# A macaron block (FFN, state-space mixer, FFN) on one core: calls in another order around the second and third tile and in the last two tiles

**Profiler page.** How to read it: one execution, slowest core, us unless ns; L and a number is a source line. 1 busy time by engine, 2 the same in 40 slices (tenths; PEclk the granted TensorE clock), 3 DMA queues, 4 the chain that set the end, 5 groups by cost and what they waited for, 6 DMA issues and landing times. The chain is left out here.

```text
span 511.3 us, 7826 instructions
## 1 busy us (share of the span) xinstructions
PE 486.6 (95%) x2643; PEld 285.3 (56%) x2643; DVE 382.5 (75%) x799; ACT 310.5 (61%) x540; POOL 233.3 (46%) x220
## 2 busy tenths in 40 slices
PE   3878999989999999999999999999999999999996
PEld 2446435634576465745484466646484557634865
DVE  4889987796867877696968887696968594868462
ACT  5384864376746876386746865587729763567042
POOL 1242156327281628346562828254652736154233
PEclk9899999989999999999999999999999999999999
DMA  8700000041015300730044201520052002100101
GB/s 285 212 4 3 2 0 3 0 112 15 1 24 144 42 3 9 126 74 3 2 82 85 43 3 22 144 43 3 3 116 40 12 1 33 52 2 0 44 1 44
DMA packets 53818, 23.44 MB, mean 46 GB/s; under 512 B 41728, under 2 KB 52992, under 8 KB 53760
## 3 DMA queue, kind: packets, MB, share of 16 engines
q1 hardware_dynamic: 52944, 21.84, 19.2%
q10 hardware_dynamic: 816, 0.79, 0.5%
HBM read 8.99 MB, written 4.19 MB: 26 GB/s over the span
## 5 line engine op out<-in xcount | busy, mean ns | idle before, releaser
L498 POOL TENSOR_TENSOR hl<-h,hh 128x512 f16<-128x512 f32 x90 | 110.2, 1237 | 98.3 <-ACT hh L727 97.8
L1122 DVE SCALAR_TENSOR_TENSOR xc<-xi,cw,xc 128x512 f32<-128x512 f32 x96 | 80.4, 847 | 7.9 <-ACT xi L745 7.3
L1100 DVE SCALAR_TENSOR_TENSOR h<-sg,hsm,q 128x512 f32<-128x512 f32 x90 | 66.1, 741 | 14.6 <-POOL hl L498 8.1
L515 POOL TENSOR_TENSOR xcl<-xc,xch 128x512 f16<-128x512 f32 x32 | 41.5, 1305 | 61.5 <-ACT xch L752 61.5
L719 ACT ACTIVATE sg<-q 128x512 f32<-128x512 f32 x90 | 53.1, 592 | 25.1 <-PE q L1755 22.0
L727 ACT ACTIVATE hh<-h 128x512 f16<-128x512 f32 x90 | 55.6, 627 | 19.9 <-DVE h L1100 18.4
L1108 DVE SCALAR_TENSOR_TENSOR x<-dp,x 128x512 f32<-128x512 f32 x48 | 33.1, 689 | 41.5 <-PE dp L1755 41.4
L1755 PE MATMUL q<-xt_Bnext,wih 128*128 128x512 f16 x224 | 59.2, 379 | 0.3 <-DVE xt_Bnext L1056 0.2
L1755 PE MATMUL dp<-wo,yu 128*128 128x256 f32 x256 | 56.7, 379 | 0.0
L1755 PE MATMUL dp<-wd,hh 128*128 128x256 bf16 x384 | 52.7, 273 | 1.5 <-ACT hh L727 1.0
L1755 PE MATMUL dp<-wd,hl 128*128 128x256 bf16 x384 | 52.7, 273 | 0.6 <-issue 0.6
(11 more groups left out here) (203 smaller groups left out, 797.9 us busy)
## 6 DMA issues: line engine op xcount, KB each, us to landing
x<-in_L_attn_x_dram SPq DMA_DIRECT2D x8, 512.0 KB, 4.4
out_dram<-x SPq DMA_DIRECT2D x16, 256.0 KB, 2.5
xc<-in_L_attn_in_proj_w_dram SPq DMA_DIRECT2D x1, 1024.0 KB, 11.2
hl<-in_L_ffn_w_up_dram ACTq DMA_DIRECT2D x3, 256.0 KB, 6.3
hh<-in_L_ffn_w_gate_dram SPq DMA_DIRECT2D x3, 256.0 KB, 7.0
hh<-in_L_ffn_w_down_dram SPq DMA_DIRECT2D x1, 768.0 KB, 8.4
yu<-n_L_attn_out_proj_w_dram SPq DMA_DIRECT2D x1, 512.0 KB, 5.5
yu<-in_L_attn_x_proj_w_dram SPq DMA_DIRECT2D x1, 256.0 KB, 11.8
```

The source lines that it names most:

```text
L498: pool.tensor_tensor(HL[g.hid(k)][:, c, :], H[:, j, :], HH[g.hid(k)][:, c, :], ALU.subtract)\
L515: pool.tensor_tensor(XCL[:, m, :], XC[g.b][:, m, :], XCH[:, m, :], ALU.subtract)\
L1100: dve.scalar_tensor_tensor(out=H[:, first % 3, :], in0=SG[:, first % 2, :], scalar=HSM[:, c:c + 1], in1=q[bank][:, :], op0=ALU.mult, op1=A ...
L1122: dve.scalar_tensor_tensor(out=XC[s][:, m, :], in0=XI[s][:, m, k:k + TILE], scalar=CW[:, m, k:k + 1], in1=XC[s][:, m, :], op0=ALU.mult, op ...
```

**Old kernel.**

- time, median of 3 runs: 510.67 us (510.43 to 512.41)
- profiled execution, its own time: 513.12 us
- its span in the profile: 511.3 us
- TensorE matmul (PE) busy: 486.6 us, 95%
- VectorE (DVE) busy: 382.5 us, 75%
- ScalarE (ACT) busy: 310.5 us, 61%
- GpSimd (POOL) busy: 233.3 us, 46%
- mean granted TensorE clock: 0.993

**Computes.**

```python
x = x + 0.5 * ffn(layernorm(x), w_gate, w_up, w_down)
x = x + mixer(layernorm(x), ...)
x = x + 0.5 * ffn(layernorm(x), w_gate, w_up, w_down)

def ffn(x):                                # hidden width 768
    return (silu(x @ w_gate.T) * (x @ w_up.T)) @ w_down.T

def mixer(x):                              # inner width 512, state width 128
    x_in, z = split(x @ in_proj_w.T)
    xc = causal_depthwise_conv(x_in, conv_w, 4 taps) + conv_b
    dt_r, Bm, _ = split(xc @ x_proj_w.T)
    delta = clip(softplus(dt_r @ dt_proj_w.T + dt_proj_b), 0.001, 0.1)
    A = -exp(A_log)
    A_bar = exp(delta * A)
    B_bar = (A_bar - 1) / A * Bm
    hs = scan(h = A_bar * h + B_bar)       # along the sequence
    y = hs @ C_proj_w.T + xc * D
    return (y * silu(z)) @ out_proj_w.T
```

**Change tried.** It moves calls within the lists of the engines and adds or drops no instruction. On VectorE, `stats` and `variance_tile` of the third tile's first norm (`first`, "A") go from behind `stats(first, "C")` to a place ahead of `residual(start, "A", 0)`, and `halo(start)` goes behind the next `stats`. In the last two tiles, TensorE's list FINAL has `iz0` behind `ix2` and `cp0` ahead of `up5`; ScalarE's list has `conv_high`, `gate` and the last tile's `gate_half` and `hidden_high_half` in another order; VectorE's list has `normalize` of the last two tiles at other places.

```diff
@@ -89,11 +89,11 @@
          ("down10", "A", 0), ("down11", "A", 0), ("out00", "B", 0), ("out01", "B", 0), ("out10", "B", 0),
          ("turn0", "Bnext", 0), ("turn1", "Bnext", 0), ("out11", "B", 0))
 
-FINAL = (("ix0", "B", 7), ("ix1", "B", 7), ("iz0", "B", 7), ("ix2", "B", 7), ("iz1", "B", 7), ("ix3", "B", 7),
+FINAL = (("ix0", "B", 7), ("ix1", "B", 7), ("ix2", "B", 7), ("iz0", "B", 7), ("iz1", "B", 7), ("ix3", "B", 7),
          ("turn0", "C", 7), ("turn1", "C", 7), ("iz2", "B", 7), ("iz3", "B", 7), ("gate0", "C", 7), ("up0", "C", 7),
          ("gate1", "C", 7), ("up1", "C", 7), ("spin", "13", 7), ("xp0", "B", 7), ("spin", "3", 7), ("xd0", "B", 7),
          ("xp1", "B", 7), ("spin", "2", 7), ("gate2", "C", 7), ("up2", "C", 7), ("gate3", "C", 7), ("up3", "C", 7),
-         ("gate4", "C", 7), ("up4", "C", 7), ("gate5", "C", 7), ("up5", "C", 7), ("cp0", "B", 7), ("cp1", "B", 7),
+         ("gate4", "C", 7), ("up4", "C", 7), ("gate5", "C", 7), ("cp0", "B", 7), ("up5", "C", 7), ("cp1", "B", 7),
          ("cp2", "B", 7), ("down00", "C", 7), ("down01", "C", 7), ("cp3", "B", 7), ("down10", "C", 7),
          ("down11", "C", 7), ("out00", "B", 7), ("out01", "B", 7), ("out10", "B", 7), ("out11", "B", 7),
          ("spin", "9", 8), ("turn0", "C", 8), ("spin", "5", 8), ("gate00", "C", 8), ("up00", "C", 8),
@@ -940,13 +940,15 @@
             conv_in(late, (2,))
             silu_z(late, (1,))
             conv_begin(late, (3,))
+            conv_high(late, (0,))
             norm_hi(late, "C", (0, 1))
             silu_z(late, (2,))
             conv_in(late, (3,))
-            conv_high(late, (0,))
             silu_z(late, (3,))
-            conv_high(late, (1, 2))
-            gate(late, "C", (0, 1))
+            conv_high(late, (1,))
+            gate(late, "C", (0,))
+            conv_high(late, (2,))
+            gate(late, "C", (1,))
             hidden_high(late, "C", (0,))
             act.preload_act_table_set("natural_log_exp_and_others")
             conv_high(late, (3,))
@@ -979,10 +981,10 @@
             hidden_high_half(last, 0, (5,))
             gate_half(last, 1, (0,))
             gate_half(last, 1, (1,))
+            gate_half(last, 1, (2,))
             hidden_high_half(last, 1, (0,))
+            gate_half(last, 1, (3,))
             hidden_high_half(last, 1, (1,))
-            gate_half(last, 1, (2,))
-            gate_half(last, 1, (3,))
             hidden_high_half(last, 1, (2,))
             gate_half(last, 1, (4,))
             hidden_high_half(last, 1, (3,))
@@ -1553,9 +1555,11 @@
             skip_y(start, (0, 1))
             carry(start)
             skip_y(start, (2,))
-            halo(start)
+            stats(first, "A", (0, 1, 2, 3))
+            variance_tile(first, "A")
             residual(start, "A", 0)
             stats(start, "Bnext", (0, 1))
+            halo(start)
             skip_y(start, (3,))
             residual(start, "A", 1)
             stats(start, "Bnext", (2, 3))
@@ -1564,8 +1568,6 @@
             residual(start, "B", 0)
             normalize(start, "Bnext", (2, 3))
             stats(first, "C", (0, 1))
-            stats(first, "A", (0, 1, 2, 3))
-            variance_tile(first, "A")
             variance(first, "C", (0,))
             norm_lo(start, "Bnext", (0, 1))
             split_lo(first, "A", (0, 1))
@@ -1574,14 +1576,13 @@
             residual(Half(6), "B", 1)
             stats(late, "C", (2, 3))
             variance(late, "C", (1,))
-            normalize(late, "C", (0,))
+            normalize(late, "C", (0, 1))
             conv(late, 0, (2,))
-            normalize(late, "C", (1,))
             conv(late, 0, (1,))
             normalize(late, "C", (2,))
             conv(late, 0, (0,))
+            normalize(late, "C", (3,))
             conv(late, 1, (2,))
-            normalize(late, "C", (3,))
             conv(late, 1, (1,))
             conv(late, 1, (0,))
             conv(late, 2, (2,))
@@ -1614,9 +1615,9 @@
             stats(last, "C", (2, 3))
             normalize(last, "C", (0, 1))
             variance(last, "C", (1,))
-            normalize(last, "C", (2,))
             norm_lo_half(last, 0)
             hidden_half(last, 0, (0,))
+            normalize(last, "C", (2,))
             hidden_half(last, 0, (1,))
             hidden_half(last, 0, (2,))
             normalize(last, "C", (3,))
```

**Outcome.** Run time stayed within half a per cent, down by 0.22%.

| | before | after |
|---|---|---|
| time, median of 20 runs | 510.87 us (510.37 to 512.71) | 509.86 us (509.28 to 511.83) |
| ratio after / before | | 0.9978, 95% interval 0.9969 to 0.9986 |
| profiled execution, its own time | 513.12 us | 509.61 us |
| its span | 511.3 us | 507.8 us |

The change makes the kernel about 1.0 us faster (0.7 to 1.6 us by the interval). The two spans differ by 3.5 us, much more than the medians do. The profiled execution of before was longer than each of these 20, 2.3 us above their median; that of after lies near its median.

What follows compares the result with a forecast made beforehand. The prediction took TensorE (95% busy) to bound the kernel. Its terms, 1.9 + 1.4 + 0.2 less 0.3 us, summed to 3.2 us faster: 507.4 us, range 505.6 to 509.6 us.

Steps and rivals of the forecast that it cites:

- The clock: Eight TensorE products behind the third tile's xi wait: at full clock, 1 to 1.8 us come back; 1.4 in the sum.
- The chain to xi: Third tile's statistics and variance ahead of the residual: chain 1.9 us earlier, less 0.3 us for later residual and halo.
- strongest way to a slower kernel: Early statistics beside GpSimd's products delay second tile's residual over 1 us; end order adds waits, low clock: about 512.5 us.
- TensorE 0.9 us sooner at the wait: TensorE reaches the third tile's xi wait about 0.9 us sooner, so some 1 us of that wait stays.
- The last two tiles: New order at the kernel's end: 0.2 us gain, uncertain in sign; longest wait there 0.6 us, spins fixed.

**Why the prediction was wrong.**

The forecast was 507.4 us, 3.2 us faster, with a range up to 509.6 us; the kernel became 1.0 us faster, 509.86 us. The cause of the gain was named rightly: the third tile's statistics taken early shorten TensorE's wait for the xi copy. With that part alone the kernel took 509.83 us. The size was wrong by three terms of the sum, and a step beside the sum failed too.

- **The clock, 1.4 us of the sum.** The prediction read a low granted clock (0.50 in its trace, that is 1.2 GHz) behind TensorE's wait in the profile of before and took its end as part of the gain. That profile was of an execution of 513.12 us, where the median is 510.67 us. The median execution doesn't have it: a second profile of the unchanged kernel, 510.75 us, shows the clock at full behind the same wait, and with the wait filled with matmuls that nobody reads the kernel took 510.74 us, no gain that can be measured (ratio 0.9991, 0.9977 to 1.0005). In the first profile the low clock accounts for 1.6 us from the third tile's first up product to the end (399.9 against 398.3 us), which is most of what its time stood above the median. (The 2.06 us that the prediction set against the slow 3.05 us for eight products adds two rows that overlap; at the full clock the eight took 1.90 us.) This is the step that failed, and the largest error. The table of before had both numbers side by side, and the prediction didn't ask why they differ.
- **The chain to xi, 1.9 us less 0.3 us for a later residual and halo.** ScalarE's idle time of 1.87 us did go. But the stretch from the second tile's last C product to the third tile's up product shrank by 1.13 us only, from 26.48 to 25.35 us. The prediction priced the early statistics and variance at 2.2 us, by rows from a stretch in which GpSimd ran no products beside them. They took 3.67 us (83.81 to 87.48 us), since the two smallest operations took 0.60 and 1.31 us beside GpSimd's products. That pushed back the residual by 0.78 us, and with it the skip product (xc * D), GpSimd's last product and the output projection, which now waits 0.56 us; behind the projection in TensorE's list stands the turn that ScalarE copies before it scales. With the variance alone put behind those products they took 0.17 us each, the wait of the projection went, the same stretch was 24.57 us, which is the forecast's 1.9 us less than before, and the kernel took 508.67 us. So the 1.9 us was there to be had, and the loss on the way was 0.78 us, not 0.3. The prediction had named this delay beside GpSimd's products, at more than a microsecond, as part of the strongest way to a slower kernel; its sum took the 0.3 us. The price could be had from the trace of before, where the copy of the halo took 1.22 us beside the same products and 0.17 us in the next tile, and the same operation on the means 0.74 us in the median of its six uses.
- **TensorE 0.9 us sooner at the wait,** a step beside the sum, by which about 1 us of the wait was to stay. TensorE came 0.1 us later (23.76 against 23.65 us from the second tile's last C product to the third tile's first gate product): what it gained in small waits, it paid at the projection. With the variance late it came 0.66 us sooner.
- **The last two tiles, 0.2 us.** Nothing: from the third tile's up product to the end it is 398.2 us with the new order there and 398.3 us without, although one wait fell from 0.6 to 0.2 us. Between the two profiles of before and after, after's lead on TensorE stood at 3.72 us just behind that wait (457.12 against 453.40 us) and was back at 3.52 us at the tile's last C product (475.28 against 471.76 us), as it had been when the tile began (437.99 against 434.47 us).

The main cause of the measured outcome, then: the statistics taken early cut TensorE's wait for the xi copy from 1.80 to 0.56 us, the later projection took 0.1 us of that back, and 1.13 us are left by the traces, 1.01 us by the medians. The other 2.1 us of the forecast were the low clock, which the median execution doesn't have (1.4 us), VectorE's two small operations held up beside GpSimd (0.5 us), and the last two tiles (0.2 us).

**What to carry to other kernels.**

Before a cost is read from a trace, set the profiled execution's own time beside the median of the runs: if it lies well above, find what in it is not in the median execution, and count no gain from that. A tiny operation moved into another engine's busy stretch is not priced by one row elsewhere: read all rows of that operation, and look at what runs beside it in its new place, here GpSimd. Idle time of an engine is a good home for moved work only if the work still fits at its price there; here the statistics kept theirs, and the two small operations of the variance did not.

**What the runs showed of the hardware.**

Behind the same wait on TensorE the granted clock stood at 1.00 in one execution (1.80 us idle before) and fell to 0.50 in another (1.96 us idle before). What decided between them these runs don't show. In its section "What's actually happening", the Trainium skill's page TensorE: Matmul & The Clock Gate says of the first matmuls of a kernel that how many run at the low clock changes from run to run. Here two executions of one list of matmuls differ in mid-kernel, of which that sentence does not speak.

VectorE's operations did not suffer alike beside GpSimd's products: four statistics took 1.40 us there and 1.39 us elsewhere, four aggregations 0.38 us in both places, while a tensor_scalar on four elements a partition went from 0.16 to 1.31 us, and a copy of twelve elements a partition from 0.16 us, where the change put it, to 1.22 us.
